# Early feed-forward halves between weight tiles, and one folded matrix, in a gated recurrent layer on eight cores

## The diff under test

- The three matrices behind W_b_rank (folded W_b_state, W_c_rank, W_c_model) become one: the 64x64 product is computed transposed and twice side by side (`wsmT`, 64x128), then multiplied by W_c_model, which is loaded into an idle row-tile buffer, into a 128x2048 matrix in PSUM that ScalarE evicts as `wcm16`. W_b_rank is then only converted to f16 (`wbr16`), no longer transposed and multiplied.
- Loads: W_b_rank goes early on ScalarE's queue; the first row tile's load waits for the first weight tile; the third row tile's load goes ahead of the first two transposes, the fourth after them.
- The first halves of row tiles 0 and 1 are cut into pieces of 5 or 6 of 16 steps between weight tiles 10 to 15; each uses another half of the accumulator (`ybank`), and the counts follow (`ycount`).
- ScalarE and VectorE get a new order: row tile statistics earlier, a fourth tile's in the weight stage, and the first pair taken out of the loop.

```diff
--- before.py
+++ after.py
@@ -64,7 +64,8 @@
         q32 = sb("q32", [128, D])
         v16 = sb("v16", [128, 2, D], F16)
         xT = sb("xT", [128, NX, NT, 128], F16)
-        wbr2 = sb("wbr2", [128, NT, 64], F16)
+        wbr16 = sb("wbr16", [128, NT, 64], F16)
+
         wcm16 = sb("wcm16", [128, D], F16)
         z2sb = sb("z2sb", [128, 2, 128], F16)
         stats = sb("stats", [128, SR, 16])
@@ -81,9 +82,8 @@
         wbsB = sb("wbsB", [64, 256])
         wbsT = sb("wbsT", [128, 2, 64])
         wcrS = sb("wcrS", [128, 2, 64])
-        wsm = sb("wsm", [64, 64])
+        wsmT = sb("wsmT", [64, 128])
         wbrS = sb("wbrS", [128, NT, 64])
-        wbrT = sb("wbrT", [64, 4, 128])
 
         ffnps = es.enter_context(nc.psum_tensor("ffnps", [128, D], F32))
         pps = ExitStack()
@@ -120,6 +120,7 @@
         d_out = sem("d_out")
 
         a_pre = sem("a_pre")
+        a_wbr = sem("a_wbr")
         a_wq = sem("a_wq")
         a_we = sem("a_we")
         a_sum = sem("a_sum")
@@ -145,6 +146,9 @@
         L = C - 1
         PARTS = [(0, 1024), (1024, 1536), (1536, 2048)]
 
+        ycount = lambda c, h: 2 * c + h + 1 if c >= 2 else 2 * h + c + 1
+        ybank = lambda c, h: h if c >= 2 else c
+
         zcount = lambda c, h: 4 * (c // 2) + 2 * h + c % 2 + 1
 
         @block.sync
@@ -158,19 +162,18 @@
             def transpose(c):
                 sync.wait_ge(d_v, c + 1)
                 if c >= NX:
-                    sync.wait_ge(p_ffn, 2 * (c - NX) + 2)
+                    sync.wait_ge(p_ffn, ycount(c - NX, 1))
                 sync.dma_start_transpose(out=xT[:, c % NX, :, :],
                                          in_=v16[:, c % 2, :]).then_inc(x_tr[c % NX], 16)
 
-            sync.wait_ge(sm_ld, 32)
-            sync.wait_ge(row_ld, 32)
+            sync.wait_ge(w_ld[0], 16)
             uload(0)
-            sync.dma_start(out=wbrS[:], in_=wbr_h.rearrange("(t p) n -> p t n", p=128)
-                           ).then_inc(wbr_ld, 16)
             uload(1)
+            sync.dma_start(out=ub[3][0:64, :], in_=wcm_h).then_inc(wcm_ld, 16)
+            uload(2)
             transpose(0)
             transpose(1)
-            uload(2)
+            sync.wait_ge(a_pre, 6)
             uload(3)
             sync.wait_ge(p_wt, NT)
             sync.wait_ge(a_wq, NT)
@@ -197,6 +200,8 @@
             scalar.dma_start(out=wbsA[:], in_=wbs_h).then_inc(sm_ld, 16)
             scalar.dma_start(out=wcrS[:], in_=wcr_h.rearrange("(j p) n -> p j n", p=128)
                              ).then_inc(sm_ld, 16)
+            scalar.dma_start(out=wbrS[:], in_=wbr_h.rearrange("(t p) n -> p t n", p=128)
+                             ).then_inc(wbr_ld, 16)
 
             def evict(done, dst, src):
                 scalar.wait_ge(p_pre, done)
@@ -257,7 +262,7 @@
                                   scale=st(c, XS)).then_inc(a_zs, 1)
 
             def silu(c):
-                scalar.wait_ge(d_y, 2 * c + 2)
+                scalar.wait_ge(d_y, ycount(c, 1))
                 scalar.activation(out=y16[:, c % 2, :], in_=y16[:, c % 2, :],
                                   func=ACT.Silu).then_inc(a_silu, 1)
 
@@ -265,35 +270,39 @@
             evict(2, drep[:], zps[:])
             evict(3, brep[:], ffnps[:])
             evict(4, wbsT[:], ffnps[:, 0:128].rearrange("p (a b) -> p a b", a=2))
-            evict(5, wsm[:], ffnps[0:64, 512:576])
+            evict(5, wsmT[:], ffnps[0:64, 512:640])
             scalar.wait_ge(d_cst, 7)
-            FIRST = {1: 0, 5: 1, 10: 2}
+            SUM = {1: 0, 3: 1, 8: 2, 14: 3}
             for oc in range(NT):
-                if oc in (1, 5, 10):
-                    msum(FIRST[oc])
-                if oc in (2, 6, 11):
-                    msquare(FIRST[oc - 1])
+                if oc in SUM:
+                    msum(SUM[oc])
+                if oc - 1 in SUM:
+                    msquare(SUM[oc - 1])
                 quant(oc)
                 if oc >= 1:
                     wevict(oc - 1)
-                    if oc <= 8:
-                        k = oc - 1
-                        if k % 2 == 0:
-                            evict(6 + k, wbrT[:], ffnps[0:64, 0:512].rearrange(
-                                "p (a b) -> p a b", a=4))
-                        else:
-                            t = 4 * (k // 2)
-                            evict(6 + k, wbr2[:, t:t + 4, :], ffnps[:, 512:768].rearrange(
-                                "p (a b) -> p a b", a=4))
+                if oc == 5:
+                    evict(6, wcm16[:], ffnps[:])
+                if oc == 7:
+                    scalar.wait_ge(wbr_ld, 16)
+                    scalar.activation(out=wbr16[:], in_=wbrS[:], func=ACT.Identity).then_inc(a_wbr, 1)
                 if oc == 10:
                     z2evict(0)
             wevict(NT - 1)
             xnorm(0)
             xnorm(1)
-            for a in range(0, C, 2):
+            zevict(0, 0)
+            zevict(1, 0)
+            moments(4)
+            zevict(0, 1)
+            zevict(1, 1)
+            silu(0)
+            z2evict(1)
+            xnorm(2)
+            xnorm(3)
+            for a in range(2, C, 2):
                 zevict(a, 0)
-                if a >= 1:
-                    silu(a - 1)
+                silu(a - 1)
                 if a + 3 < C:
                     moments(a + 3)
                 zevict(a + 1, 0)
@@ -402,11 +411,12 @@
                                      op1=ALU.subtract).then_inc(d_rnd, 1)
 
             def yhalf(c, h):
-                vector.wait_ge(p_ffn, 2 * c + h + 1)
+                b = ybank(c, h)
+                vector.wait_ge(p_ffn, ycount(c, h))
                 if c == 0:
                     vector.wait_ge(a_wq, NT)
                 vector.scalar_tensor_tensor(out=y16[:, c % 2, h * 1024:(h + 1) * 1024],
-                                            in0=ffnps[:, h * 1024:(h + 1) * 1024],
+                                            in0=ffnps[:, b * 1024:(b + 1) * 1024],
                                             scalar=st(c, XS),
                                             in1=brep[:, h * 1024:(h + 1) * 1024],
                                             op0=ALU.mult, op1=ALU.add).then_inc(d_y, 1)
@@ -441,26 +451,38 @@
                     rowmax(0)
                 if oc == 4:
                     scaled(0)
-                if oc == 7:
+                if oc == 5:
                     rowmax(1)
-                if oc == 8:
+                if oc == 6:
                     scaled(1)
                 if oc == 10:
+                    rowmax(2)
+                if oc == 11:
                     rnd(0)
                     rnd(1)
-                if oc == 12:
-                    rowmax(2)
             wback(NT - 1)
+            yhalf(0, 0)
             wevict(NT - 2)
+            yhalf(1, 0)
             wevict(NT - 1)
-            for a in range(0, C, 2):
+            scaled(2)
+            rowmax(3)
+            dterm(0)
+            scaled(3)
+            yhalf(0, 1)
+            rowmax(4)
+            dterm(1)
+            ssum(0)
+            ssum(1)
+            rnd(2)
+            rnd(3)
+            gate(0)
+            for a in range(2, C, 2):
                 b = a + 1
-                if a >= 1:
-                    yhalf(a - 1, 1)
+                yhalf(a - 1, 1)
                 if a + 2 < C:
                     scaled(a + 2)
-                if a >= 1:
-                    gate(a - 1)
+                gate(a - 1)
                 yhalf(a, 0)
                 if b + 2 < C:
                     rowmax(b + 2)
@@ -518,10 +540,14 @@
             tensor.transpose(ffnps[0:128, 64:128], wbsA[:, 128:256],
                              ident[0:64, 0:64]).then_inc(p_pre, 1)
             tensor.wait_ge(a_pre, 4)
-            tensor.matmul(ffnps[0:64, 512:576], wbsT[:, 0, :], wcrS[:, 0, :],
-                          start=True, stop=False)
-            tensor.matmul(ffnps[0:64, 512:576], wbsT[:, 1, :], wcrS[:, 1, :],
-                          start=False, stop=True).then_inc(p_pre, 1)
+            for k in range(2):
+                col = 512 + 64 * k
+                tensor.matmul(ffnps[0:64, col:col + 64], wcrS[:, 0, :], wbsT[:, 0, :],
+                              start=True, stop=False)
+                mm = tensor.matmul(ffnps[0:64, col:col + 64], wcrS[:, 1, :], wbsT[:, 1, :],
+                                   start=False, stop=True)
+                if k == 1:
+                    mm.then_inc(p_pre, 1)
 
             def wtile(oc):
                 tensor.wait_ge(d_wd, oc + 1)
@@ -544,7 +570,7 @@
                     for k in range(2):
                         h = 64 * k
                         mm = tensor.matmul(zps[h:h + 64, 0:128] if p else ffnps[h:h + 64, 1024:1152],
-                                           wbr2[:, t, :], xT[:, (2 * p + k) % NX, t, :],
+                                           wbr16[:, t, :], xT[:, (2 * p + k) % NX, t, :],
```

(97 more changed lines are left out.)

## What the kernel has to compute

```python
xn = layernorm(x)                                   # x: (8, 4096, 2048) f32
state = xn @ W_b_rank @ W_b_state                   # 2048 -> 64 -> 256
state = butterfly(state, A_factors)                 # 8 levels of 2x2
s = state @ W_c_rank @ W_c_model + D_vec * xn       # 256 -> 64 -> 2048
w_scale = max|weight| per row / 127;  w_q = round(weight / w_scale)
x_scale = max|xn| per row / 127;      x_q = round(xn / x_scale)
g = silu((x_q @ w_q.T) * x_scale * w_scale + bias)  # 2048 -> 2048
out = x + s * g
```

## Where the time went without the edit

| what | value |
|---|---|
| span | 609.2 us (cores: 604.4 to 609.2) |
| busy: TensorE / VectorE / ScalarE | 530.3 (87%) / 484.9 (80%) / 377.9 us (62%) |
| feed-forward matmuls, L577 | 2016 of 382 ns (busy share as recorded) |
| chain that ended last | TensorE 74%, DMA 9%, VectorE 7%, ScalarE 4% |
| VectorE rescale of a weight tile, L361 | 753 ns |
| ScalarE rounding of a weight tile, L209 | 2089 ns |
| granted clock, 76 to 99 us / 99 to 124 / 124 to 154 / 154 to 609 us | 0.53 / 0.68 / 0.87 / 1.00 |
| TensorE busy in the same stretches | 12.2 of 23 / 12.8 of 25 / 27.1 of 30 / 449.0 of 455 us |

### One profiled run, no edit

One profiled execution on the slowest core, in us unless ns is written; L12 is line 12 of the kernel. 1 busy time (PEld: TensorE's weight loads), 2 busy tenths in 40 slices (PEclk: granted clock), 3 DMA queues, 4 the chain that ended last, 5 costly groups with the idle time before them and its releaser, 6 DMA issues.

```text
span 609.2 us, 8594 instructions; the slowest of 8 cores (604.4 to 609.2 us)
## 1 busy us (share of the span) xinstructions
PE 530.3 (87%) x3008; PEld 253.0 (42%) x3008; DVE 484.9 (80%) x539; ACT 377.9 (62%) x320; POOL 65.5 (11%) x88
## 2 busy tenths in 40 slices
PE   2136538389999999999999999999999999999995
PEld 1125434334444444444444444444444444444442
DVE  5629846849897988888888888888888888889566
ACT  3437827676867675757585858585858585855431
POOL 3001100001101010101010101010101010101000
PEclk9999957569999999999999999999999999999999
DMA  4955885135655646455737374847464666535113
GB/s 142 285 203 191 257 200 187 65 103 169 179 173 173 192 155 203 143 178 168 225 122 237 110 223 129 235 116 231 121 225 128 217 134 212 142 135 139 70 69 138
DMA packets 81051, 102.39 MB, mean 168 GB/s; under 512 B 70322, under 2 KB 70386, under 8 KB 70898
## 3 DMA queue, kind: packets, MB, share of 16 engines
q1 hardware_dynamic: 73664, 51.91, 32.3%
q0 software_dynamic: 6992, 49.82, 22.1%
q10 hardware_dynamic: 354, 0.13, 0.1%
HBM read 52.05 MB, written 33.55 MB: 141 GB/s over the span
## 4 chain that ended last, share of the span: by engine, by line
PE 74%; DMA 9%; DVE 7%; ACT 4%; issue 4%; SPq 1%; POOL 0%; DVEq 0%; ACTq 0%; POOLq 0%
PE ffnps L577 68%; DMA wbrS<-Wbr 5%; PE zps L564 3%; PE zps L546 3%; DVE wstat L350 2%; DMA ub<-u 2%; DVE stats L372 1%; ACT wq L209 1%; SPq L162 1%; ACT q L229 1%; DVE wT L367 1%; DMA xT<-v 1%; PE tps L532 1%; DMA wcrS<-Wcr 1%; ACT xn L240 1%
## 5 line engine op out<-in xcount | busy, mean ns | idle before, releaser
L577 PE MATMUL ffnps<-wT,xT 128*128 128x512 f16 x2016 | 447.6, 382 | 1.0 <-DVE xT L401 1.0
L577 PEld LDWEIGHTS ffnps<-wT,xT 128*128 128x128 f16 x2016 | 194.3, 98 | 246.2 <-issue 20.8
L408 DVE SCALAR_TENSOR_TENSOR y<-ffnps,stats,brep 128x1024 f16<-128x1024 f32 x63 | 80.7, 1281 | 33.6 <-PE ffnps L577 33.6
L255 ACT ACTIVATE zs<-zps,stats 128x1024 f16<-128x1024 f32 x64 | 70.4, 1101 | 53.5 <-PE zps L564 49.2
L224 ACT ACTIVATE q<-ub 128x2048 f32<-128x2048 f32 x32 | 61.0, 1905 | 47.9 <-DVE stats L372 35.4
L240 ACT ACTIVATE xn<-v,stats 128x2048 f16<-128x2048 f16 x32 | 63.8, 1996 | 40.8 <-DVE zs L422 40.8
L372 DVE TENSOR_REDUCE stats<-q 128x1 f32<-128x2048 f32 x32 | 72.8, 2276 | 4.4 <-ACT q L229 4.4
L431 DVE TENSOR_TENSOR ub<-zs,ub 128x2048 f32<-128x2048 f16 x31 | 71.1, 2292 | 3.2
L229 ACT ACTIVATE q<-ub,stats 128x2048 f32<-128x2048 f32 x32 | 64.0, 2002 | 2.7
L532 PE MATMUL tps<-ident,wq 128*128 128x128 f16 x256 | 28.3, 298 | 41.1 <-DVE wq L361 35.5
L261 ACT ACTIVATE y<-y 128x2048 f16<-128x2048 f16 x31 | 59.1, 1906 | 0.8 <-DVE y L408 0.8
(11 more groups left out here) (70 smaller groups left out, 207.1 us busy)
## 6 DMA issues: line engine op xcount, KB each, us to landing
ub<-u SPq DMA_DIRECT2D x32, 1024.0 KB, 5.7
out<-ub POOLq DMA_DIRECT2D x31, 1024.0 KB, 4.2
stg<-Wff POOLq DMA_DIRECT2D x16, 1024.0 KB, 7.9
wbrS<-Wbr SPq DMA_DIRECT2D x1, 512.0 KB, 32.5
wcm<-Wcm POOLq DMA_DIRECT2D x2, 256.0 KB, 22.5
xT<-v SPq DMA_TRANSPOSE x32, 4.3
out<-ub SPq DMA_DIRECT2D x1, 512.0 KB, 2.7
out<-ub SPq DMA_DIRECT2D x2, 256.0 KB, 2.5
```

Of the source, the lines that this page charges most:

```text
L255: scalar.activation(out=zs[:, c % 2, h * 1024:(h + 1) * 1024], in_=zps[:, (c % 2) * 1024:(c % 2 + 1) * 1024], func=ACT.Identity, scale=st( ...
L408: vector.scalar_tensor_tensor(out=y16[:, c % 2, h * 1024:(h + 1) * 1024], in0=ffnps[:, h * 1024:(h + 1) * 1024], scalar=st(c, XS), in1=bre ...
L577: mm = tensor.matmul(ffnps[:, og * 512:(og + 1) * 512], xT[:, c % NX, t, :], wT[:, t, og * 512:(og + 1) * 512], start=(t == 0), stop=(t == ...
```

## Timing with the edit

The kernel now needs 3.4% less time.

The kernel takes 592.97 us (median, 591.17 us the lowest); the kernel before, measured beside it, takes 614.56 us. The ratio is 0.9664 with a 95% interval of 0.9609 to 0.9719; it leaves out one execution of each kernel in a slower state (661.09 us after, 635.11 us before), without which the median before is 613.49 us.

What follows compares the result with a forecast made beforehand. TensorE bounds the kernel from 154 us, VectorE with holes the weight stage before; 13 us back there and some 6 us behind it start the second pair 19 to 20 us earlier, giving 592 us, range 582 to 603.

Steps and rivals of the forecast that it cites:

- Two terms of the sum: Second pair begins near 134 us, 19 to 20 us earlier; from there TensorE runs without gaps, so the end moves equally.
- the two holes: Weight stage: W_b_rank's load holds TensorE until 38.8 us; a transpose, then the third row tile's load, hold ScalarE until 95.5 us.
- 13 us back in the weight stage: Weight stage: removing both waits, less new small waits and two early evictions, finishes the last weight tile near 112 us.
- The prediction's bound: Weight stage: VectorE's work on 16 tiles, some 83 us from 18 us, could end near 101 to 106 us.
- the stretch behind the last weight tile: Before the second pair: two halves, 14 us, remain, but statistics, transposes and rounding need 18 to 20 us; some 6 us gained.
- from the second pair to the end nothing changes: From 153.57 us before: TensorE runs without gaps at full clock, so an earlier second pair brings the end forward.
- The way to the other side: Early halves at half clock, 28 us instead of 14, stall transposes; W_b_rank's load delays the first weight tile; about 628 us.

## Review

### Why the time was right, and two of its terms were not

The forecast was 592 us and the kernel takes 592.97 us. The direction, the range and the mechanism held: the weight stage of the kernel before had holes, and filling them with the loads and with matmuls brings the steady pairs forward. Two terms of the sum missed in opposite directions: the second pair came 7 us earlier than forecast, and the stretch from there to the end, taken as unchanged, grew by 9 us. That the total came out within 1 us is luck.

**The main cause.** The change makes the weight stage denser and puts matmuls into it. The last weight tile's transposes begin at 102.98 us on the slowest core after, against 122.79 us on the slowest core before, and the second pair of row tiles begins 26.6 us earlier (126.99 against 153.57 us). Of this, 17.6 us reach the end of the span (609.2 to 591.6 us). By runs: with the loads reordered alone the kernel took 602.6 us, against 612.5 us for the kernel before beside it, about 10 us; with everything but row tile 1's early half it took 598.1 us; with that half 593.0 us. So the loads are about half of the gain, row tile 1's early half about a quarter, and the other quarter, some 4.5 us, is what folding the matrices, placing the roundings later, cutting row tile 0's half and the new order of the first pair did together. Two parts of the rest were tried: the earlier statistics of row tile 1 make no measurable difference (593.3 us without them), and leaving both halves uncut costs 2 us by the medians (595.0 us), not clear of the noise. The fold and the later roundings were not tried by themselves.

**Step: the two holes.** The prediction named the load of W_b_rank and the load of row tile 2, queued behind a transpose, and took both at face value from the chain of waits. The first holds: the changes to the loads without row tile 2's, that is W_b_rank's and row tile 0's, account for 8.3 us. They also make a smaller hole, since row tile 0's load lands only at 25.2 us: ScalarE stands 5.6 us for it, and the rounding behind it gives VectorE its longest wait that is left, 5.5 us. The second is not a hole of its own: with row tile 2's load alone moved ahead the kernel took 610.9 us, less than 2 us faster. The chain follows the wait that ended last, but in the kernel before two ended some 2 us apart, and a third followed. Lines of its timeline:

```profile
93.40 1.29 DVE L401 TENSOR_SCALAR xT<-xT 128x2048 f16<-128x2048 f16 x2 [9.07 <-PE ffnps L546]
...
95.54 1.91 ACT L224 ACTIVATE q<-ub 128x2048 f32<-128x2048 f32 x1 [12.47 <-DMA ub<-u]
...
102.88 1.06 PE L532 MATMUL tps<-ident,wq 128*128 128x128 f16 x16
```

ScalarE got its row tile at 95.5 us, VectorE got `z2` at 93.4 us after 9.1 us, and TensorE finished the whole early half only at 102.9 us, ahead of the next weight tile in its program. Without ScalarE's wait, VectorE still waited 3.6 us for `z2` on the slowest core, and TensorE was through with the half at 100.1 us, 2.8 us earlier.

**Step: 13 us back in the weight stage, so that the last weight tile is done near 112 us.** Its transposes begin 19.8 us earlier (102.98 instead of 122.79 us), 7 us more than forecast, and end at 104.0 us. The prediction's bound was near: it had VectorE's own work, from the first weight tile at 18 us, allow 101 to 106 us. What it then deducted for new waits was too large; from 76 to 99 us VectorE is busy for 21.8 of 23 us, where it was for 11.4.

**Step: the stretch behind the last weight tile.** The prediction gave a gain of 6 us there; from the start of the last tile's transposes to the second pair it is 24.0 us instead of 30.8, a gain of 6.8 us. But the reason given, that the second pair's statistics and transposes and not TensorE set it, does not hold: TensorE's row has no gap from 109.07 us to the second pair at 126.99 us, and with row tile 1's early half put back behind the weight stage, the second pair began 4.6 us later on the same core, and the kernel lost 5.1 us.

**Step: from the second pair to the end nothing changes.** This is the step that failed most: the prediction had TensorE bound there without gaps, so that an earlier second pair would bring the end as much forward. Before, 455.6 us lie between the start of the second pair and the end on the slowest core; after, 464.6 us on its slowest core. The 9.0 us are one place, the first small product (`z2`) for the third pair. This timeline of the kernel after shows it, with the DMA queue that issues the loads and transposes (SPq), the stores (POOL) and VectorE's scaling of the fifth and sixth row tiles (`v`), core 6; an x2 of SPq merges two issues, and the first line ends with the issue of row tile 6's load at 135.4 us:

```profile
117.94 17.77 SPq L159 DMA_DIRECT2D ub<-u  x2
...
131.15 0.58 POOL L702 DMA_DIRECT2D out<-ub  x1 [16.55 <-DVE ub L441]
...
133.01 1.35 DVE L403 TENSOR_SCALAR v<-ub,stats 128x2048 f16<-128x2048 f32 x1
...
135.86 16.67 SPq L166 DMA_TRANSPOSE xT<-v  x2
...
138.47 0.58 POOL L702 DMA_DIRECT2D out<-ub  x1 [6.01 <-DVE ub L441]
...
143.91 1.35 DVE L403 TENSOR_SCALAR v<-ub,stats 128x2048 f16<-128x2048 f32 x1
```

and the pieces of its chain that end in the wait:

```profile
143.91 1.36 DVE v L403
145.31 0.04 issue
145.36 0.04 issue
145.40 9.50 DMA xT<-v
154.90 0.24 issue
155.14 1.92 PE zps L572 x32
```

In the kernel before, core 0, the first finished row tile is stored here:

```profile
148.90 0.58 POOL L664 DMA_DIRECT2D out<-ub  x1 [9.82 <-DVE ub L431]
```

TensorE has run ahead of VectorE. Before, the first finished row tile is stored at 148.90 us, 4.7 us ahead of the second pair's start; after, at 131.15 us, 4.2 us behind it. The load of row tile 6 waits for that store, the transposes stand behind that load in the same queue, and they share the DMA engines with it and with the next store: the fifth row tile's takes 17.2 us to land, the sixth's 9.5 us, where 4.3 us are usual. TensorE stands for 6.1 us, and then runs the next product in 1.92 instead of 1.08 us and the next half in 9.09 instead of 7.08 us: 6.1 + 0.8 + 2.0 = 8.9 us. The core that escapes it shows the price: core 2 waits 0.42 us there, keeps the full clock, and ends at 582.2 us.

The loss goes with the new order of the first pair. In the three profiled kernels with the old order (the kernel before, and it with the loads or row tile 2's load alone moved), all 24 cores store the first row tile 4.7 to 6.7 us ahead of the second pair and need 455.6 to 456.0 us from there to the end, also where that pair begins at 135.2 us. In the five with the new order, all 40 cores store it 3.1 to 4.2 us behind and need 456.3 to 464.8 us. No run changed that order alone.

Is the order of that queue the cause of the loss? Only of the form that it takes. With the fifth row tile's transpose issued ahead of row tile 6's load, the transposes land after 4.3 to 4.9 us and TensorE's wait for them falls to 1.0 us or less on every core, but the time is 590.99 us, not told apart from 592.97: ScalarE then waits 5.0 us for the load of row tile 6, frees PSUM late, and TensorE waits 1.6 to 3.9 us for that. So the runs show a shortage at the third pair in either order. That VectorE's finishing of the first row tile is at the root of it fits the store times, but no run moved that work alone, and it stays open.

**The way to the other side.** The prediction's way to a slower kernel, early halves at half the clock and a first weight tile delayed by W_b_rank's load, did not come about: the first piece took 3.99 us for 10 matmuls, but those after it 2.3 to 2.8 us for 10 or 12, the rate of a half of 32 in 7.08 us, and the first weight tile was taken up by VectorE at 14.7 us, earlier than before (18.2 us).

### What to carry to other kernels

A chain of waits names one wait among several that may end within ten microseconds of one another; before its whole length is counted as a gain, read for every engine when it would have been free without it. When the engine that sets the time is brought forward by tens of microseconds, check which engine feeds it a stage later and how far ahead that one is: the first finished tile's store, and the load that needs its buffer, are good marks. A gain that all cores must show counts only at the slowest one: here the loads alone left the last weight tile between 102.7 and 116.6 us over the cores, and the full change between 102.5 and 104.2.

### What the runs showed of the hardware

- A DMA transpose of a 128x2048 f16 tile mostly lands after 4.3 us (the median from 100 to 220 us before). It landed after 17.2 us where a 1 MB load had gone out just ahead of it in its queue and a 1 MB store ran beside it; with the transpose issued ahead of that load, after 4.3 to 4.9 us. The Trainium skill, "DMA: Bandwidth & Descriptors", section "Issuing engines are not separate DMA queues", says that DMAs from the scalar, sync and GpSimd engines run on the same 16 DMA engines and interleave; the trace agrees, with the transposes on the sync engine's queue and the stores on GpSimd's: beside the late transposes the store of 138.47 us took 13.2 us to land, where the median is 4.7, and the DMA share is 1.08 to 1.41 in four of the five 3 us stretches from 139 to 154 us.
- A pause of some microseconds can cost TensorE more than the pause. After 6.1 us without work on core 6 the granted clock from 154 to 157 us, where it begins again, is 0.54 and in the next 3 us 0.50, the lower of its two levels, and the half behind it takes 9.09 instead of 7.08 us; after 0.42 us on core 2 it stays at 1.00. In the kernel after, a pause of 2.53 us on core 1 makes the stretch to the end 2.6 us longer than before, and one of 2.73 us on core 0 makes it 4.5 us longer. The Trainium skill, "TensorE: Matmul & The Clock Gate", section "What's actually happening", has the clock at one of two levels, throttled by default and released by activity; the durations here agree, 1.05 or 1.87 us for the same 16 weight transposes.
- The granted clock of the page is not to be trusted at the start: in both kernels it reads 1.00 for the first 70 us, while the 16 transposes of a weight tile take 1.86 us there, as they do later in stretches at 0.5, and 1.05 us at the full clock.
